# Sigmoid attention: eight instead of seven f16 key tiles in a query tile, with part of the row sums on GpSimd, and three early waits moved

**Profile.** How to read it: one execution, slowest core, us unless ns; L and a number is a source line. 1 busy time by engine, 2 the same in 40 slices (tenths; PEclk the granted TensorE clock), 3 DMA queues, 4 the chain that set the end, 5 groups by cost and what they waited for, 6 DMA issues and landing times.

```text
span 2094.6 us, 53140 instructions; the slowest of 8 cores (2087.8 to 2094.6 us)
## 1 busy us (share of the span) xinstructions
PE 2053.4 (98%) x20172; PEld 1189.1 (57%) x20172; DVE 1530.5 (73%) x2015; ACT 1043.5 (50%) x1594; POOL 37.9 (2%) x21
## 2 busy tenths in 40 slices
PE   5999999999999999999999999999999999999999
PEld 3544888888888886444444444444444444443444
DVE  6673366666666665688989898888988898888322
ACT  4411222332322222476867677777777776764111
POOL 2300000000000000000000000000000000000000
PEclk9999999999999999999999999999999999999999
DMA  5722000000000020110010210110301001023543
GB/s 172 241 81 81 11 2 2 2 1 1 2 2 2 1 61 22 41 32 17 18 42 13 60 35 22 33 22 12 82 16 39 17 17 37 18 63 92 170 155 118
DMA packets 106184, 97.20 MB, mean 46 GB/s; under 512 B 46928, under 2 KB 88656, under 8 KB 105936
## 3 DMA queue, kind: packets, MB, share of 16 engines
q1 hardware_dynamic: 105520, 92.25, 15.0%
q0 software_dynamic: 416, 1.57, 0.3%
HBM read 68.37 MB, written 25.43 MB: 45 GB/s over the span
## 4 chain that ended last, share of the span: by engine, by line
PE 88%; DVE 7%; issue 3%; DMA 1%; ACT 1%; DVEq 0%; SPq 0%; ACTq 0%
PE sc L784 15%; PE accp L820 11%; PE accp L812 6%; PE accp L845 5%; PE accp L847 5%; PE accp L846 5%; PE accp L717 3%; PE accp L719 3%; PE accp L718 3%; PE accp L563 3%; PE accp L564 3%; PE accp L567 3%; PE sc L630 3%; PE sc L632 3%; PE sc L631 3%
## 5 line engine op out<-in xcount | busy, mean ns | idle before, releaser
L1344 DVE TENSOR_TENSOR slotB<-slotB 128x1024 f32<-128x1024 f32 x448 | 547.6, 1222 | 25.7 <-DVE slotB L1344 0.9
L1652 ACT ACTIVATE slotB<-sc 128x1024 f32<-128x1024 f32 x512 | 524.6, 1025 | 53.6 <-PE sc L784 48.0
L784 PE MATMUL sc<-slotC 64*64 64x512 f16 x6144 | 421.7, 378 | 2.4 <-DVE slotC L1206 1.6
L784 PEld LDWEIGHTS sc<-slotC 64*64 64x64 f16 x6144 | 173.0, 107 | 290.2 <-issue 217.2
L717 PE MATMUL accp<-slotB,slotC 128*128 128x256 f16 x768 | 209.2, 272 | 10.3 <-DVE slotB L1129 10.3
L719 PE MATMUL accp<-slotB,slotC 128*128 128x256 f16 x768 | 209.3, 273 | 0.0
L718 PE MATMUL accp<-slotB,slotC 128*128 128x256 f16 x768 | 209.3, 273 | 0.0
L820 PE MATMUL accp<-slotB 64*64 64x512 f32 x1376 | 176.2, 589 | 0.0
L1127 DVE CAST slotB<-slotB 128x512 f16<-128x512 f32 x168 | 71.0, 423 | 141.8 <-ACT slotB L1537 141.0
L845 PE MATMUL accp<-slotA,slotC 128*128 128x512 f16 x448 | 170.4, 380 | 0.0
L846 PE MATMUL accp<-slotA,slotC 128*128 128x512 f16 x448 | 169.8, 379 | 0.0
(11 more groups left out here) (200 smaller groups left out, 3364.2 us busy)
## 6 DMA issues: line engine op xcount, KB each, us to landing
slotC<-x SPq DMA_DIRECT2D x16, 512.0 KB, 5.0
v_d<-slotB SPq DMA_DIRECT2D x32, 256.0 KB, 2.3
slotB<-rc_d SPq DMA_DIRECT2D x64, 128.0 KB, 3.6
at_d<-slotB SPq DMA_DIRECT2D x64, 128.0 KB, 2.1
slotA<-at_d SPq DMA_DIRECT2D x16, 512.0 KB, 4.4
slotA<-x SPq DMA_DIRECT2D x16, 512.0 KB, 5.7
out<-slotA SPq DMA_DIRECT2D x16, 512.0 KB, 4.3
slotC<-wvT SPq DMA_DIRECT2D x8, 512.0 KB, 13.3
```

Of the source, the lines that this page charges most:

```text
L784: mm = pe.matmul(b[64 * r:64 * r + 64, 512 * h:512 * h + 512], kx[hs, ks], qx[hs, qs], start=first, stop=final)
L1344: dve.tensor_tensor(asum[n % 2], asum[n % 2], sig[i % 8], ALU.add).then_inc(asum_done, 1)
L1652: act.activation(sig[i % 8], ps[i % 2][:, :], AF.Sigmoid, scale=0.125).then_inc(sig_done, 1)
```

**Timings so far.**

| | before |
|---|---|
| median of 3 runs | 2095.57 us (2094.11 to 2097.12) |
| profiled execution, time | 2096.46 us |
| its span, slowest core | 2094.6 us (cores 2087.8 to 2094.6) |
| TensorE busy | 2053.4 us, 98% |
| VectorE busy | 1530.5 us, 73% |
| ScalarE busy | 1043.5 us, 50% |
| GpSimd busy | 37.9 us, 2% |
| row sum step on VectorE (L1344), mean | 1222 ns, x448 |
| chain that ended last | PE 88%, DVE 7%, issue 3% |
| granted TensorE clock | 0.997 of full speed |

**Computes.**

```python
xn = layernorm(x)                                   # [8, 2048, 1024]
# attention, 16 heads of 64
q, k, v = (split_heads(xn @ W.T) for W in (Wq, Wk, Wv))
w = sigmoid((q @ k.T) * 64 ** -0.5)
w = w / (w.sum(-1) + 1e-6)
attn = merge_heads(w @ v) @ Wo.T
# coupling network, three cycles
gf = global_net(xn.mean(1))
out = xn
for _ in range(3):
    tf = coupling_net(out)                          # 1024-1024-512-256-1, gelu, sigmoid
    c = 0.1 + adaptive_range * (0.7 * gf + 0.3 * tf - 0.5) * 2.0
    out = out + c * twist(out)
return x + attn + out
```

**Change tried.**

`SPLIT_MANY` has eight entries, and the order of the keys is changed so that a split step always meets the same tiles. A third buffer pair for the halves takes the place of the second weight block, so the blocks of projection weights now go one by one through `wblk[0]`. In pairs 0 to 6 the eight split tiles form four couples: GpSimd adds the first to the second in place, and VectorE adds the couple's sum to the row sum up to four steps after the second. In the first stage the low halves of value weight chunks 6 and 7 go from VectorE to GpSimd, and ScalarE makes their high halves earlier. The last unit of the projection of pair 0 uses another PSUM bank, and TensorE waits for its low half at the fifth score step and not before the first.

```diff
+QK_BANK = [0, 1, 2, 3, 0, 1, 2, 4]
-KEYS = [7, 8, 0, 9, 10, 1, 11, 2, 12, 3, 13, 4, 14, 5, 15, 6]
-SPLIT_MANY = [2, 5, 7, 9, 11, 13, 15]
+KEYS = [8, 9, 10, 0, 11, 12, 1, 2, 3, 13, 4, 5, 6, 14, 7, 15]
+SPLIT_MANY = [3, 6, 7, 8, 10, 11, 12, 14]
+COUPLES = [(3, 6), (7, 8), (10, 11), (12, 14)]
+FIRST_OF = {a: b for a, b in COUPLES}
+SECOND = [b for a, b in COUPLES]
+ADD_AT = {b + min(4, NKT + 1 - b): b for b in SECOND}
-RQ_KT = 11
+RQ_KT = 12
-WO_KT = [4, 12]
+WO_KT = [4, 9]
...
         sig_hl = [(C16[:, 30720:31744], C16[:, 31744:32768]),
-                  (cf.bitcast(F16)[:, 0:1024], cf.bitcast(F16)[:, 1024:2048])]
+                  (cf.bitcast(F16)[:, 0:1024], cf.bitcast(F16)[:, 1024:2048]),
+                  (wblk[1].bitcast(F16)[:, 0:1024], wblk[1].bitcast(F16)[:, 1024:2048])]
...
             def load_block(n, src, pair):
-                if n >= 2:
-                    sp.wait_ge(spl_done, 2 * (n - 1))
-                sp.dma_start(wblk[n % 2].ap().rearrange("p (kc o) -> p kc o", kc=8),
-                             pair_cols(src, pair)).then_inc(blk_in[n % 2], 16)
+                if n > 0:
+                    sp.wait_ge(spl_done, 2 * n)
+                sp.dma_start(wblk[0].ap().rearrange("p (kc o) -> p kc o", kc=8),
+                             pair_cols(src, pair)).then_inc(blk_in[0], 16)
...
# GpSimd
             for t in range(2, NTT):
+                if t == 3:
+                    for kc in range(6, 8):
+                        ks = slice(kc * 1024, (kc + 1) * 1024)
+                        pool.wait_ge(wvh_done, kc + 1)
+                        pool.tensor_tensor(wv_hl[1][:, ks], wv_st[kc], wv_hl[0][:, ks],
+                                           ALU.subtract).then_inc(wvp_done, 1)
                 pool.wait_ge(xnt_done, t + 1)
...
+            for n in range(NG - NQT):
+                for a, b in COUPLES:
+                    i, j = n * NKT + a, n * NKT + b
+                    pool.wait_ge(slo_done, SPLIT_NO[j] + 1)
+                    pool.tensor_tensor(sig[j % 8], sig[i % 8], sig[j % 8], ALU.add).then_inc(cpl_done, 1)
...
# TensorE, last block of the coupling network and start of attention
-                    b = bank[n % 4]
+                    b = bank[QK_BANK[n]]
-                    if h % 2 == 0 and n >= 4:
+                    if h % 2 == 0 and 4 <= n < NQU - 1:
                         pe.wait_ge(qlo_done, n - 3)
+                    if h == 2 * NQU - 2:
+                        pe.wait_ge(ge_done, 14 * NCY)
...
-            pe.wait_ge(qlo_done, NQU)
+            pe.wait_ge(qlo_done, NQU - 1)
             for i in range(NG * NKT):
+                if i == LAG:
+                    pe.wait_ge(qlo_done, NQU)
...
# VectorE, row sums
-                dve.wait_ge(sig_done, i + 1)
                 if kt == 1:
+                    dve.wait_ge(sig_done, i + 1)
...
-                    dve.wait_ge(asum_done, n * 15 + kt - 1)
+                    if couples_in(n) and kt in SECOND:
+                        dve.wait_ge(cpl_done, couple_no(i) + 1)
+                    else:
+                        dve.wait_ge(sig_done, i + 1)
+                    dve.wait_ge(asum_done, sums_upto(i) - 1)
                     dve.tensor_tensor(asum[n % 2], asum[n % 2], sig[i % 8],
                                       ALU.add).then_inc(asum_done, 1)
...
-                sum_step(i)
+                if n > 0 and kt + NKT in ADD_AT and couples_in(n - 1):
+                    sum_step((n - 1) * NKT + ADD_AT[kt + NKT])
+                if kt in ADD_AT and couples_in(n):
+                    sum_step(n * NKT + ADD_AT[kt])
+                if not couples_in(n) or (kt not in FIRST_OF and kt not in SECOND):
+                    sum_step(i)
...
# ScalarE
+            value_high(6)
+            value_high(7)
             root(2)
             high_half(2)
             normal(4)
-            value_high(6)
-            value_high(7)
...
-                if h == 0 and k >= 2:
-                    act.wait_ge(av_done, SPLIT_STEPS[k - 2] + 1)
+                if h == 0 and k >= 3:
+                    act.wait_ge(av_done, SPLIT_STEPS[k - 3] + 1)
...
                 if i >= 8:
                     act.wait_ge(av_done, i - 7)
-                    act.wait_ge(asum_done, sums_upto(i - 8))
+                    if couples_in((i - 8) // NKT) and (i - 8) % NKT in FIRST_OF:
+                        act.wait_ge(cpl_done, couple_no(i - 8 - (i - 8) % NKT + FIRST_OF[(i - 8) % NKT]) + 1)
+                    else:
+                        act.wait_ge(asum_done, sums_upto(i - 8))
```

More of the change, by code:

```diff
@@ L158, in build_nc @@
         wvl_done = sem("wvl_done")
+        wvp_done = sem("wvp_done")
         vprj_done = sem("vprj_done")
@@ L204, in build_nc @@
         slo_done = sem("slo_done")
+        cpl_done = sem("cpl_done")
         av_done = sem("av_done")
@@ L303, in build_nc, with couples_in, sum_order, sums_total @@
         abv = ab.rearrange("p (t k) -> p t k", t=NTT)
-        def sums_upto(i):
-            return (i // NKT) * 15 + max(i % NKT, 1)
+        def couples_in(n):
+            return len(COUPLES) if n < NG - NQT else 0
+        def sum_order(n):
+            c = couples_in(n)
+            order = []
+            for kt in range(1, NKT + 2):
+                if c and kt in ADD_AT:
+                    order.append(ADD_AT[kt])
+                if kt < NKT and (c == 0 or (kt not in FIRST_OF and kt not in SECOND)):
+                    order.append(kt)
+            return order
+        def sums_total(n):
+            return sum(len(sum_order(m)) for m in range(n))
+        def sums_upto(i):
+            n, kt = i // NKT, i % NKT
+            return sums_total(n) + sum_order(n).index(max(kt, 1)) + 1
+        def couple_no(i):
+            n, kt = i // NKT, i % NKT
+            return min(n, NG - NQT) * len(COUPLES) + SECOND.index(kt)
         def units_upto(pair, idx):
@@ L381, in _ @@
             load_tile(7)
-            sp.wait_ge(wvl_done, 8)
+            sp.wait_ge(wvl_done, 6)
+            sp.wait_ge(wvp_done, 2)
             for s in range(NTT):
@@ L428, in load_block @@
             def load_block(n, src, pair):
-                if n >= 2:
-                    sp.wait_ge(spl_done, 2 * (n - 1))
-                sp.dma_start(wblk[n % 2].ap().rearrange("p (kc o) -> p kc o", kc=8),
-                             pair_cols(src, pair)).then_inc(blk_in[n % 2], 16)
+                if n > 0:
+                    sp.wait_ge(spl_done, 2 * n)
+                sp.dma_start(wblk[0].ap().rearrange("p (kc o) -> p kc o", kc=8),
+                             pair_cols(src, pair)).then_inc(blk_in[0], 16)
             def load_wo(kc):
-                n = NBLK + kc
-                sp.wait_ge(spl_done, 2 * (n - 1))
-                sp.dma_start(wblk[n % 2][:, :], rows(woT, kc, D)).then_inc(blk_in[n % 2], 16)
+                if kc == 0:
+                    sp.wait_ge(spl_done, 2 * NBLK)
+                elif kc == 1:
+                    sp.wait_ge(av_done, NKT * (NG - NQT))
+                else:
+                    sp.wait_ge(spl_done, 2 * (NBLK + kc - 1))
+                sp.dma_start(wblk[kc % 2][:, :], rows(woT, kc, D)).then_inc(blk_in[kc % 2], 16)
             def store_at(n):
@@ L486, in _ @@
             load_block(0, wqT, PC)
-            load_block(1, wkT, PC)
             sp.wait_ge(kv_done, 10 * NF)
@@ L490, in _ @@
             load_v(1)
-            w = 2
+            load_block(1, wkT, PC)
             for n in range(NG):
@@ L500, in _ @@
                         load_x(t)
+                if n == NG - NQT:
+                    load_wo(1)
                 if n > 0:
@@ L505, in _ @@
                         load_v(pair // 2 + 1)
[L506 to L509, removed]
+                    if pair + 2 < NCH:
+                        load_block(2 * pair + 2, wqT, pair + 2)
                     if pair == NCH - 2:
                         load_wo(0)
-                        load_wo(1)
+                if qc == 3 and pair + 2 < NCH:
+                    load_block(2 * pair + 3, wkT, pair + 2)
                 if pair == NCH - 1 and qc < 3:
@@ L585, in _ @@
                 pe.wait_ge(wvh_done, kc + 1)
-                pe.wait_ge(wvl_done, kc + 1)
+                if kc < 6:
+                    pe.wait_ge(wvl_done, kc + 1)
+                else:
+                    pe.wait_ge(wvp_done, kc - 5)
                 for s in range(2):
@@ L806, in value_step @@
                     v16 = v.bitcast(F16)
-                    sh, sl = sig_hl[SPLIT_NO[i] % 2]
+                    sh, sl = sig_hl[SPLIT_NO[i] % 3]
                     for vo, sx in ((2 * o, sh), (2 * o + 128, sh), (2 * o, sl)):
@@ L825, in denominators @@
             def denominators(n):
-                pe.wait_ge(asum_done, 15 * (n + 1))
+                pe.wait_ge(asum_done, sums_total(n + 1))
                 pe.wait_ge(raw_done, n + 1)
@@ L989, in _ @@
             low_half(2)
-            value_weights(6)
             low_half(3)
-            value_weights(7)
             value_low(0)
```

(26 more changed lines are left out.)

**Outcome.** The kernel now needs 4.8% more time.

The changed kernel is slower: the ratio to the kernel before is 1.048 (95% interval 1.045 to 1.051, from the executions with the least disturbed clock), and ten executions took 2186.8 to 2411.4 us, where the kernel before took 2094.5 us; four further executions took 2167.9 to 2461.1 us. The median of the ten is 2356.4 us, since in six of the ten, cores of one die ran at a mean granted clock of 0.85 to 0.90; what follows compares stretches and cores at nearly full clock.

A forecast was written before the change was run, and what follows sets the result against it. The prediction took TensorE to bound the attention stage and summed 5.9 us from shorter f16 products with 4.0 and 1.5 us from two early waits to 11.4 us, giving 2084 us, range 2078 to 2093.

The forecast's parts named there:

- The cost of the overlap: Attention stage, VectorE beside GpSimd's adds: up to 4 x 1.4 = 5.6 us per query tile, at most 32.7 of 34.2 us.
- the low halves have four steps of slack, so TensorE should stay fed: Attention query tiles: despite VectorE's load of at most 32.7 of 34.2 us, TensorE would not wait; no loss charged.
- The other side: Attention: stretched sums and low halves make TensorE or ScalarE wait 1 us in each of 28 query tiles, 2112 us; slower 0.09.
- the shorter products: Query tiles of pairs 0 to 6: 28 more f16 tiles, each 0.21 us shorter on TensorE, 5.9 us saved.
- The early moves: First stage: TensorE's waits before a value chunk (4.4 us) and the first scores (1.6 us) shrink, saving 4.0 and 1.5 us.

**Why the prediction was wrong.**

**The main cause.** The prediction was 2084 us and faster; the kernel became 4.8% slower. GpSimd's 112 adds of two SBUF blocks hold up VectorE's instructions with two SBUF operands, in lumps of up to 2.15 us, and in front of work that TensorE is waiting for. With the adds alone taken away and VectorE's instructions the same (the first tile of each couple is then left out of the row sums), VectorE's busy time fell from 1620.0 to 1427.9 us, TensorE's holes in the attention stage from 50.2 us to 5.8 us (the idle part of 865 to 1880 us, core 0), and the kernel took 2090.6 us instead of 2186.8 us or more. Of that, 60 us are seen on cores at nearly full clock (2082 to 2089 us against 2142 to 2149 us); the rest is a lower clock, taken up below. In the changed kernel neither VectorE nor ScalarE waits for the result of an add (core 0, same stage), so the loss isn't the time until an add is done.

**The cost of the overlap was foreseen, but too small.** The prediction charged VectorE 1.4 us for each add, from one subtraction of 2.60 us beside an add of 2.35 us in the kernel before; it was 1.72 us. That was the milder of two cases, and the trace of the kernel before has the other one too, at 28.84 us, where the add was issued while an earlier subtraction still ran:

```profile
28.84 3.14 POOL L536 TENSOR_TENSOR slotB<-slotB 128x1024 f32<-128x1024 f32 x1
...
29.70 3.37 DVE L971 TENSOR_TENSOR slotB<-slotC,slotB 128x1024 f16<-128x1024 f32 x1
```

In the changed kernel this is the rule: on core 0, 105 of the 112 adds were issued while a VectorE instruction of two SBUF operands ran, and they took 3.19 to 3.32 us; the other seven took 2.35 or 2.36 us. The Trainium skill, SBUF — State Buffer, section "Who interferes with whom", says that a VectorE instruction with two SBUF inputs contends with a GpSimd instruction that reads SBUF, and that the order of issue decides who blocks. The trace of the changed kernel agrees for the adds: a low half that began at 1133.48 us beside an add of 1132.57 to 1135.77 us took 3.37 us, which is nearly the 2.29 us to the add's end and one normal instruction of 1.22 us. With GpSimd multiplying one operand in place, just as long (3.40 us each), the loss was 0.50 us, which a block for the whole instruction doesn't explain.

**The step that failed: "the low halves have four steps of slack, so TensorE should stay fed".** The prediction added up VectorE's time over a query tile (32.7 of 34.2 us) and took a sum below the limit as enough. That failed twice, in the size of the sum and in the way of counting. The size: between the first and the 28th denominator product, of which there is one at the end of each query tile (27 query tiles, core 0), VectorE was busy for 915.73 us, 33.9 us a tile, where TensorE needs 33.93 us. The four adds took 7.0 us of it and not 5.6 us, since the same 27 tiles without them have 725.40 us. The 1.5 us to spare were not there. (The kernel before has 30.4 us of work in a tile of 34.14 us; the prediction had read 30.8 of 34.4 us.) The rows are those of the kernel before, the changed one, the one without the adds, the one with all sums on VectorE and the one with two of four adds (VectorE's busy time is the third after the bounds and length):

```profile
905.16:1827.03 921.87, 921.87 (x11124) 414.23 (x11120) 819.55 (x816) 677.65 (x917) 0.00 (x0) 1.00 0.12 30
895.92:1878.06 982.14, 931.92 (x11240) 437.55 (x11236) 915.73 (x736) 700.58 (x971) 341.19 (x108) 0.99 0.11 28
894.50:1814.30 919.80, 918.00 (x11240) 420.55 (x11240) 725.40 (x736) 697.83 (x971) 0.00 (x0) 1.00 0.12 30
897.71:1819.40 921.69, 917.99 (x11240) 420.52 (x11238) 843.40 (x844) 698.45 (x971) 0.00 (x0) 1.00 0.12 30
894.69:1839.70 945.01, 927.91 (x11236) 431.64 (x11232) 816.91 (x737) 698.47 (x971) 149.83 (x54) 0.99 0.11 30
```

The way of counting: with all sums on VectorE and nothing on GpSimd, VectorE worked 31.2 us a tile and the kernel took 2089.9 us; with two of the four adds on GpSimd it worked 30.3 us, no more than in the kernel before (30.4 us), and undisturbed cores took 2105 to 2109 us, against 2081 to 2090 us. What decides there is the longest delay in front of a result that is wanted soon. The low halves of the weights do have slack, but with four adds it was used up: 34 waits, 33.5 us. These waits came, but for one of 0.3 us, only where VectorE was also full (33.9 of 33.93 us), so how much of them is the full engine and how much the single long instruction was not separated. And one low half has almost none, that of the last projection unit of a pair, which the next pair's first scores need: with all sums on VectorE its wait is 0.5 us, behind a stretched instruction 2.3 to 2.7 us, seven times, 16.7 us, unchanged (16.6 us) when half of the adds were taken away.

**The other side had been named, but too small.** The strongest rival of the prediction, with the low chance of 0.09 for a slower kernel, was 1 us of holes in each of 28 query tiles. Query tiles 2 to 28 took 982.1 us on core 0 after the change and 921.9 us before (from one denominator product to the next), so 2.2 us more each, and 2.4 us if the shorter products are counted.

**The shorter products: right per tile, wrong in the sum.** The prediction took 5.9 us for 28 f16 products that are each 0.21 us shorter. The query tile did go from 34.14 to 33.93 us wherever VectorE kept up. But with all sums on VectorE the tiles 2 to 28 took 921.7 us against 921.9 us: the new order and its burst of low halves cost 0.7 us at each change of pair and 0.25 us in two other tiles. That kernel, early moves included, took 2089.9 us, the early moves alone 2089.0 us: the eighth f16 tile was worth nothing measurable here even without GpSimd.

**The early moves: right in sum, partly by luck.** Forecast 5.5 us, measured 6.5 us with these moves alone (2088.98 against 2095.45 us). The waits of 4.4 and 1.6 us are gone on core 0, but the scores begin 7.9 us earlier, and a wait of 2.0 us on the next producer comes back, where the prediction had left 0.5 us for it. What makes up for it is in part the clock: from 40 to 60 us it was granted at 0.83 in the kernel before, in which that 4.4 us hole lies, and at 1.00 with the early moves.

**The clock.** The prediction had no term for it. On core 7 of the changed kernel the granted clock was 0.82 of full speed for 164 us (the second row), and again later:

```profile
900.00:996.00 96.00, 90.68 (x1072) 42.23 (x1068) 91.45 (x81) 66.65 (x94) 35.58 (x12) 1.00 0.13 30
996.00:1160.00 164.00, 164.00 (x1676) 69.61 (x1672) 132.11 (x108) 104.87 (x145) 47.51 (x16) 0.82 0.09 21
```

The stretch begins a few microseconds behind a hole of 2.33 us at a change of pair, and so does the second one, behind a hole of 2.68 us; core 0 had the same holes and no such stretch. On cores 4 and 5 one began at 938 us, behind a hole of 1.16 us before a product. These stretches are what lies between 2149 us (the slowest core at nearly full clock) and 2185.5 us: the two cores with one of them took 2162 and 2165 us, the two with two 2182 and 2185.5 us. Cores with a mean clock below 0.99 stood in all 14 executions of the changed kernel and in 5 of 6 with two adds; without adds in 4 of 10, with all sums on VectorE in 2 of 10, with the early moves alone in 1 of 8, and for the kernel before on that chip in 3 of 23. So they were more frequent in the kernels that have holes. Whether the holes bring them about is open: the run that made holes without GpSimd met a chip whose clock was low for the kernel before too.

**What to carry to other kernels.**

Work given to GpSimd is not free for VectorE if both read two SBUF operands: compare what the add costs VectorE beside it (1.72 us here) with what it costs on VectorE (1.22 us), and look in the old trace for the longest instruction that overlapped, not for one of them. Compare an engine's work by the query tile and not by its busy share: the share hides that the tile itself became longer (93% here was 33.9 us of work against 33.93 us). A busy share below 100% doesn't clear an in-order engine: find the result on it that another engine wants soonest, and ask how late the longest single instruction in front can make it. Read a gain per step only where the engines behind it have room, and look at the borders between stages, where slack is smallest.

**What the runs showed of the hardware.**

- A VectorE instruction of 1.22 us beside a GpSimd add of two SBUF operands took up to 3.38 us. The add took 3.19 to 3.32 us where it was issued while such a VectorE instruction ran (105 of 112, core 0 of the changed kernel) and 2.35 or 2.36 us where none did (the other seven), as if each waited for the one in front of it. With two adds a query tile there were 28 adds of each kind: behind the shorter ones the low half took 2.6 us in 27 of 28 cases, behind the longer ones 3.4 us in all.
- A GpSimd instruction of 3.40 us with one SBUF operand took 0.50 us from VectorE in the mean, one of 3.12 us with two operands 1.72 us; the longest low half was 2.1 us beside the former and 3.4 us beside the latter. Why the former takes anything, and so little, was not found out.
- Right behind holes of 2.3 us, TensorE ran for some microseconds at 1.2 GHz: twelve matmuls in 1.25 us instead of 0.65 us, after five of seven holes on core 0 with two adds on GpSimd.
- The kernel with GpSimd's adds left out and VectorE adding half of the couples spent 7.8 us more in its last pair than the one with the early moves alone; VectorE waited there for the DMA that brings the denominators back. This wasn't followed up.
